# Flamingo block: all scores of the next batch element between the exps, y's statistics over whole rows, and the output in one VectorE operation

**Trace summary.** One profiled execution on the slowest core, in us unless ns is written; L12 is line 12 of the kernel. 1 busy time (PEld: TensorE's weight loads), 2 busy tenths in 40 slices (PEclk: granted clock), 3 DMA queues, 4 the chain that ended last, 5 costly groups with the idle time before them and its releaser, 6 DMA issues.

```text
span 423.4 us, 6175 instructions
## 1 busy us (share of the span) xinstructions
PE 311.8 (74%) x1980; PEld 169.8 (40%) x1994; DVE 305.0 (72%) x712; ACT 248.2 (59%) x360; POOL 213.3 (50%) x387
## 2 busy tenths in 40 slices
PE   0066972676668897598948897598859994979795
PEld 0033530353335553355424553364425642544342
DVE  5679479677895799749984799659971896078432
ACT  1744749297384865467653865467644575477740
POOL 6502430242436744667446644675554755567851
PEclk9999995599696999689986999699977998899999
DMA  5999929901293089312934098305802303030725
GB/s 190 304 238 335 239 76 270 166 1 51 71 178 51 0 176 199 38 38 59 233 82 76 0 192 183 76 0 101 174 19 56 58 20 74 2 76 0 123 53 149
DMA packets 112623, 46.85 MB, mean 111 GB/s; under 512 B 103760, under 2 KB 103760, under 8 KB 112080
## 3 DMA queue, kind: packets, MB, share of 16 engines
q1 hardware_dynamic: 109904, 38.07, 43.7%
q10 hardware_dynamic: 2688, 8.39, 5.5%
HBM read 17.05 MB, written 4.19 MB: 50 GB/s over the span
## 4 chain that ended last, share of the span: by engine, by line
DVE 40%; PE 32%; POOL 10%; issue 6%; ACT 6%; DMA 3%; SPq 2%; ACTq 0%; POOLq 0%; DVEq 0%
PE ps_q L854 10%; DVE neg_max L1132 8%; PE ps_f L928 5%; PE ps_s L838 3%; DVE amax_y L1208 3%; DVE amax_h L1241 3%; POOL pT L531 3%; DVE k_src L1123 3%; PE ps_f L909 3%; DVE bn_y L1181 2%; POOL h_int L486 2%; ACT pT L684 2%; DVE ends_y L1183 2%; DVE ends_y L1182 2%; PE ps_f L868 2%
## 5 line engine op out<-in xcount | busy, mean ns | idle before, releaser
L684 ACT ACTIVATE pT<-ps_s,exp_scale 128x768 f32<-128x768 f32 x64 | 57.8, 903 | 76.7 <-PE ps_s L839 76.1
L1132 DVE TENSOR_REDUCE neg_max<-ps_s 128x3 f32<-128x384 f32 x128 | 66.0, 551 | 46.2 <-PE ps_s L818 46.2
L531 POOL TENSOR_SCALAR_AFFINE_SELECT pT<-pT 128x256 f32<-128x256 f32 x128 | 57.7, 477 | 58.8 <-ACT pT L684 57.6
L854 PE MATMUL ps_q<-pT,v_aug 128*64 128x256 f32 (+1 forms) x512 | 66.0, 386 | 15.0 <-POOL pT L531 14.8
L909 PE MATMUL ps_f<-w_sign,yT 128*128 128x512 f16 x256 | 66.0, 380 | 6.2 <-ACT yT L658 5.6
L670 ACT ACTIVATE h<-ps_f,dq_y 128x512 f32<-128x512 f32 x64 | 43.5, 684 | 34.8 <-PE ps_f L911 24.0
L813 PE MATMUL ps_s<-k_stack,q_stack 96*128 96x128 f16 x128 | 31.3, 245 | 30.2 <-DMA k_stack<-k_src 15.7
L854 PEld LDWEIGHTS ps_q<-pT,v_aug 128*64 128x64 f32 x512 | 35.4, 156 | 42.3 <-POOL pT L531 21.1
L838 PE MATMUL ps_s<-q_stack,k_stack 128*128 128x256 f16 x128 | 34.4, 322 | 22.2 <-ACT pT L684 21.0
L1241 DVE TENSOR_REDUCE amax_h<-h 128x1 f32<-128x1024 f32 x32 | 38.5, 1212 | 8.1 <-ACT h L670 7.9
L818 PE MATMUL ps_s<-mask,ident_b 128*128 128x256 bf16 x128 | 40.4, 315 | 0.0
(11 more groups left out here) (140 smaller groups left out, 661.7 us busy)
## 6 DMA issues: line engine op xcount, KB each, us to landing
x_in<-in_x SPq DMA_DIRECT2D x8, 512.0 KB, 3.8
v_in<-in_ctx SPq DMA_DIRECT2D x8, 512.0 KB, 4.7
out_y<-y_out SPq DMA_DIRECT2D x16, 256.0 KB, 2.3
h<-in_w1T ACTq DMA_DIRECT2D x2, 1024.0 KB, 11.7
h<-in_w2T ACTq DMA_DIRECT2D x2, 1024.0 KB, 8.6
h_int<-in_w1T ACTq DMA_DIRECT2D x1, 1024.0 KB, 6.8
hT<-in_w1T ACTq DMA_DIRECT2D x1, 1024.0 KB, 8.9
h_int<-in_w2T ACTq DMA_DIRECT2D x1, 1024.0 KB, 5.7
```

What stands on the lines that cost most here:

```text
L531: last = pool.affine_select(out=diag, in_=diag, pattern=[[0, 2], [1, P]], compare_op=ALU.is_ge, fill=0.0, base=0, channel_multiplier=-1)
L684: act.activation(pT[p % 4][:], ps_s[0][:, :, 0:CAUSAL], ACT.Exp, scale=exp_scale[n % 2][:]).then_inc(exp_done, 1)
L854: last = pe.matmul(ps_q[p % 2][2 * HD * j:2 * HD * (j + 1), 0, queries], v_aug[:, k, 2 * p + j, :], pT[p % 4][:, j, keys], start=k == 0, s ...
L1132: dve.tensor_reduce(neg_max[:, :, ORDER[i]], score_bank(i)[:, 0:CAUSAL].rearrange("p (s k) -> p s k", k=P), AX.X, ALU.max, negate=True).th ...
```

**Starting point.**

- time, median of 3: 428.97 us (423.67 to 430.34)
- profiled execution: 425.45 us, span 423.4 us
- busy: TensorE, VectorE: 311.8 us (74%), 305.0 us (72%)
- busy: ScalarE, GpSimd: 248.2 us (59%), 213.3 us (50%)
- chain that ended last: VectorE 40%, TensorE 32%, GpSimd 10%
- row maxima (VectorE): 128 of 551 ns
- output add on GpSimd (L515): 12 of 1,265 ns
- output scaling on ScalarE (L700): 12 of 688 ns

**Task.**

```python
# x, ctx: (8, 256, 512) float32; 16 heads of 32; w1 (2048, 512), w2 (512, 2048)
x = x + tanh(g_xattn) * mha(layernorm(x), ctx, ctx)      # causal
x = x + tanh(g_ffn)   * ffn(layernorm(x))

def bit_linear(x, w, b, dim_in):
    x_norm = x / sqrt(mean(x * x) + 1e-6) * dim_in ** -0.5
    scale = 127.0 / clip(max(abs(x_norm), axis=-1), 1e-5)
    x_q = clip(round(x_norm * scale), -128, 127) / scale
    return einsum('bsd,od->bso', x_q, sign(w) * mean(abs(w))) + b

def ffn(x):
    return bit_linear(gelu(bit_linear(x, w1, b1, 512)), w2, b2, 2048)
```

**Patch.** All 16 first scores of element n+1 are made in step n, one pair after each exp's products (in steps 0 and 1 with a lag of four and two places), always in the two banks of `ps_s[1]`. VectorE takes 14 of their maxima there and the last two first thing in step n+1. y's statistics are made over whole rows of 512 at the head of the next step, and its largest |value| by one reduction over the centred rows. The residual's fourth group goes from VectorE to GpSimd. The output is made by one VectorE operation that reads PSUM. The sums of w2 and the scale of each weight are made at other places of steps 0 to 2, and the transposes of q and k are issued in two halves with the loads between them.

```diff
-EARLY = 14
-AHEAD = 10
-LONE = EARLY - 2
+KEYS_AT = 5
 def score_bank(i):
-    return ps_s[1][:, i % 2, :] if i < LONE or i % 4 >= 2 else ps_s[0][:, i % 4, :]
+    return ps_s[1][:, i % 2, :]
 ...
 # GpSimd
-def finish(f, t):
-    pool.wait_ge(down_kept, NT * f + t + 1 + CREDIT)
-    pool.tensor_tensor(y_out[t][:], y_out[t][:], x_mid[f % 3][:, t, :],
-                       ALU.add).then_inc(y_done, 1)
 ...
 # ScalarE
-def keep_down(f, t):
-    act.activation(y_out[t][:], down_bank(f, t), ACT.Copy,
-                   scale=dq_h[f % 2][:, t:t + 1]).then_inc(down_kept, 1)
 ...
 # TensorE, each step
+lag = (4, 2)[n] if n < 2 else 0
+def next_scores(slot):
+    if prep and slot >= lag:
+        scores(n + 1, 2 * (slot - lag))
+        scores(n + 1, 2 * (slot - lag) + 1)
-if attn:
-    scores(n, 10)
-    scores(n, 11)
 if ffn:
     for t in range(NT):
         turn_y(f, t)
+    up(f, 0)
+    up(f, 1)
-if attn:
-    scores(n, 12)
-    scores(n, 13)
 ...
+if attn:
+    turn_max(n)
+if ffn:
+    up(f, 2)
+    if 1 <= f <= alone:
+        down(f - 1, 1, 0)
 ...
 shifted(n, 0)
+next_scores(0)
 shifted(n, 1)
-next_scores(0)
+next_scores(1)
 times_v(n, 0)
 shifted(n, 2)
+next_scores(2)
 times_v(n, 1)
 shifted(n, 3)
-if ffn:
-    down(f, 0, 0)
-next_scores(2)
 turn_back(n, 0)
+next_scores(3)
 times_v(n, 2)
 shifted(n, 4)
 if ffn:
-    down(f, 0, 1)
+    down(f, 0, 0)
 ...
 # VectorE
+def y_stats(n):
+    dve.wait_ge(mid_ready, GROUPS * (n + 1))
+    for t in range(NT):
+        order.mark(dve.bn_stats(bn_y[:, t, :], x_mid[n % 3][:, t, :]))
 ...
 def y_centre(n):
     for t in range(NT):
         order.mark(dve.tensor_scalar(xc[:, t, :], x_mid[n % 3][:, t, :], mv_y[:, t, 0:1],
                                      None, ALU.subtract))
-    order.mark(dve.tensor_tensor(end_y[:, 0], end_y[:, 0], mv_y[:, :, 0], ALU.subtract))
-    order.mark(dve.tensor_tensor(end_y[:, 1], end_y[:, 1], mv_y[:, :, 0], ALU.add))
-    order.wait()
-    order.mark(dve.tensor_tensor(amax_y[:], end_y[:, 0], end_y[:, 1], ALU.max))
+    order.wait()
+    order.mark(dve.tensor_reduce(amax_y[:], xc[:], AX.X, ALU.max, apply_absolute_value=True))
 ...
 def finish(f, t):
-    dve.scalar_tensor_tensor(out=y_out[t][:], in0=ps_s[f - alone][:, t, :],
+    dve.scalar_tensor_tensor(out=y_out[t][:], in0=down_bank(f, t),
 ...
 # VectorE, each step
 if attn:
     row_max(n, 14, 15)
     split_max(n)
 ...
+if y < B:
+    y_stats(y)
+if attn:
+    spread_max(n)
+if y < B:
+    y_centre(y)
+largest_h(f, 0, 0)
+if y < B:
+    y_limit(y)
+largest_h(f, 0, 1)
+if y < B:
+    y_round(y)
+    scale_y(y)
+if 1 <= f <= alone:
+    finish(f - 1, 1)
+round_h(f, 0)
+largest_h(f, 1, 0)
+row_max(n + 1, 0, 1)
+largest_h(f, 1, 1)
+row_max(n + 1, 2, 3)
+k_largest(after)
+row_max(n + 1, 4)
+k_largest_all(after)
+row_max(n + 1, 5)
+stats1(after)
+k_scales(after)
+row_max(n + 1, 6, 7)
+scale_att(n, 0)
+norm1(after)
+row_max(n + 1, 8, 9)
+scale_att(n, 1)
+q_low(after)
+row_max(n + 1, 10, 11)
+scale_att(n, 2)
+round_h(f, 1)
+finish(f, 0)
+row_max(n + 1, 12, 13)
+scale_att(n, 3)
+k_low(after)
```

More of the change, by code:

```diff
@@ L334, in turn, with turn_qk @@
                                        ).then_inc(done[half], 16)
[L336 to L340, removed]
+            def turn_qk(n, half):
+                if half == 0:
+                    if n >= 2:
+                        sp.wait_ge(shifted_ready, PAIRS * (n - 1))
                     for t in range(NT):
-                        if half == 0:
-                            sp.wait_ge(ql_ready, NT * n + t + 1)
-                            sp.wait_ge(qh_ready, NT * n + t + 1)
+                        sp.wait_ge(ql_ready, NT * n + t + 1)
+                        sp.wait_ge(qh_ready, NT * n + t + 1)
                         turn(q_stack[n % 2], q_src, t, half, q_stacked[n % 2])
                     for t in range(NT):
-                        if half == 0:
-                            sp.wait_ge(kl_ready, NT * n + t + 1)
-                            sp.wait_ge(kh_ready, NT * n + t + 1)
+                        sp.wait_ge(kl_ready, NT * n + t + 1)
+                        sp.wait_ge(kh_ready, NT * n + t + 1)
+                        turn(k_stack[n % 2], k_src, t, half, k_stacked[n % 2])
+                else:
+                    for t in range(NT):
+                        turn(q_stack[n % 2], q_src, t, half, q_stacked[n % 2])
+                    for t in range(NT):
                         turn(k_stack[n % 2], k_src, t, half, k_stacked[n % 2])
@@ L383, in _ @@
             sp.wait_ge(src_made, 2)
-            turn_qk(0)
+            turn_qk(0, 0)
+            turn_qk(0, 1)
             for n in steps:
                 f = n - 2
+                if n and n + 1 < B:
+                    turn_qk(n + 1, 0)
                 if n + 2 < B:
@@ L390, in _ @@
                     load_v(n + 2)
+                if n == 0:
+                    turn_qk(1, 0)
                 if n + 1 < B:
-                    turn_qk(n + 1)
+                    turn_qk(n + 1, 1)
                 if n == 0:
@@ L549, in _ @@
                     copy_v(n)
[L550 removed]
+                if 1 <= y < B:
                     gain_of_y(y)
@@ L560, in _ @@
                     rms_back(f, 0)
-                if 1 <= f <= alone:
-                    finish(f - 1, 1)
-                if ffn and not attn:
+                if 1 <= y < B:
+                    split_dq(y)
+                if not attn:
                     rms_gain(f, 1)
@@ L567, in _ @@
                     rms_back(f, 1)
-                if attn:
[L569 to L590, removed]
+                    continue
+                mask_probs(n, 0)
+                mask_probs(n, 1)
+                if n == 1:
+                    gain_of_y(0)
+                mask_probs(n, 2)
+                if ffn:
+                    rms_gain(f, 1)
+                mask_probs(n, 3)
+                if n + 2 < B:
+                    norm1(n + 2)
+                mask_probs(n, 4)
+                add_residual(n, 0)
+                if ffn:
+                    rms_limit(f, 1)
+                    rms_back(f, 1)
+                mask_probs(n, 5)
+                add_residual(n, 1)
                 if n == 1:
                     split_dq(0)
+                mask_probs(n, 6)
+                if ffn:
+                    round_h(f, 1)
+                mask_probs(n, 7)
+                add_residual(n, 2)
+                add_residual(n, 3)
         @engines.scalar
@@ L617, in take_weights, with sum_weights @@
                 act.activation(dst, stage[at], ACT.Sign).then_inc(w_signed, 1)
[L618 to L626, removed]
+            def sum_weights(piece):
+                at = piece % WB
+                if piece:
+                    act.wait_ge(w_summed[(piece - 1) % WB], (piece - 1) // WB + 1)
+                act.activation(junk[:], stage[at], ACT.Abs,
+                               accum_out=mag_part[:, piece // 4, piece % 4:piece % 4 + 1]
+                               ).then_inc(w_summed[at], 1)
+            def take_weights(piece):
+                sign_weights(piece)
+                sum_weights(piece)
             act.wait_ge(x_loaded[0], 16)
@@ L705, in _ @@
             take_weights(0)
+            take_weights(1)
+            act.wait_ge(k_stacked[0][0], STACKED)
+            load_weights(2)
+            load_weights(3)
             q_high(1)
             k_high(1)
[L708 to L712, removed]
             load_weights(4)
+            take_weights(2)
             for n in steps:
@@ L734, in _ @@
                     if not attn:
+                        square(f, 1, 0)
                         square(f, 1, 1)
-                if attn:
[L737 to L768, removed]
@@ new lines, in _ @@
+                if not attn:
+                    continue
+                exp(n, 0)
+                exp(n, 1)
+                exp(n, 2)
+                keep_oT(n, 0)
+                if ffn:
+                    square(f, 1, 0)
+                exp(n, 3)
+                keep_oT(n, 1)
+                if ffn:
+                    square(f, 1, 1)
+                exp(n, 4)
+                keep_oT(n, 2)
+                if n == 1:
+                    sign_weights(5)
+                if n and after < B:
+                    q_high(after)
@@ new lines, in _ @@
+                exp(n, 5)
+                keep_oT(n, 3)
+                if n == 0:
+                    take_weights(3)
+                    for piece in (5, 6, 7):
+                        load_weights(piece)
+                if n == 1:
+                    sum_weights(5)
+                exp(n, 6)
+                keep_oT(n, 4)
+                if n and after < B:
+                    k_high(after)
+                exp(n, 7)
+                keep_oT(n, 5)
+                if n == 1:
+                    sign_weights(6)
@@ L769, in _ @@
+                keep_oT(n, 6)
+                keep_oT(n, 7)
                 if n == 0:
@@ L810, in scores @@
```

(170 more changed lines are left out.)

147 lines of the change are left out of this document (36 added, 111 removed).

**Effect.** Run time went up by 5.9%.

The changed kernel takes 451.08 us (448.3 to 454.81, four runs) against 427.48 us: ratio 1.0589, 95% interval 1.0462 to 1.0716. It is 5.9% slower. The ratio compares only runs in the faster of the chip's two states (three of the four of the kernel before), while the medians are over all runs. The profiled execution took 450.38 us with a span of 448.7.

A forecast was written before the change was run, and what follows sets the result against it. VectorE was taken to order the kernel most, busy 36.7 of a 47.0 us step. Steps 2 to 7 give 21 us, less 2 for the weights' sums and about 1 at the tail: 18 us, 429.0 to 411, range 400 to 430.

The forecast's parts named there:

- 3.5 us gained in each steady step: Steps 2 to 7: 2 us from work and 1.5 us from moved maxima and shorter wait, 21 us in all.
- less work of VectorE: Each steady step: fewer small statistics, minima and maxima on VectorE, taken as 2 us a step.
- maxima moved out of the head: Row maxima 10 to 13 leave the head and fill VectorE's 5.57 us idle stretch; 1.5 us with the shorter wait.
- the end of the weights' sums: Moved from step 1 into the crowded head of step 2, predicted to take back 2 us.
- The rival: TensorE's in-order attention products stand behind VectorE's other work: 1.5 us more per step, 438 us; slower by over 2%: 0.10.
- the 1.4 to 3.7 us of the prediction: VectorE's net saving per step: 1.4 us sure, up to 3.7 with the hold.
- the hold: Head of a step: a 128x2 operation holds VectorE 2.34 us; the change perhaps removes these 2.3 us.
- 1.5 us more on VectorE: Each step: two outputs out of PSUM added to VectorE, 0.75 us each.

**Why the prediction was wrong.**

The prediction was 411 us with a range of 400 to 430; the measured time is 451.08 us against 427.48. It gave slower by over 2% a chance of 0.10.

**The main cause.** The changed order puts all 16 first scores and 14 row maxima between the exps, and behind them, in lists that each engine executes in order, work that other engines wait for. Two places were shown to cost most, each by putting it right alone on top of the repaired start (441.5 us): xn, the normalized x of the element after next, made behind the first scaling of the attention's output, 12.1 us (429.5 us with it ahead); and the last pair of scores ahead of the last turns of the attention's output, 10.0 us (431.5 us with it behind). Both together are worth 18.8 us. A third cost lies outside the steps: two weight loads of 1 MB issued before the last transposes of the first k have landed, 9.6 us (451.1 to 441.5 us with the wait for them back).

**The account.** The output in one VectorE operation, put alone into the kernel before, makes it 11.6 us faster. The early loads cost 9.6 us, xn and the last pair 18.8 us, and 7.3 us remain between the changed kernel with all three put right (422.7 us) and the kernel before with the new output alone (415.4 us): 9.6 + 18.8 + 7.3 - 11.6 = 24.1 us. These are differences along one chain of runs, so that they add up proves nothing; the 0.5 us to the 23.6 measured is the drift of the kernel before between two sets of runs. Where the time lies is seen when the spans of the four profiled executions are cut at the same heads:

| stretch, us | before | output alone | changed | changed, three put right |
|---|---|---|---|---|
| start to the head of step 2 | 111.6 | 111.1 | 122.6 | 107.7 |
| step 2 | 40.4 | 42.6 | 52.2 | 48.1 |
| steps 3 to 7 | 225.5 | 214.2 | 226.4 | 214.5 |
| the rest | 45.9 | 47.2 | 47.4 | 52.0 |

**The step that failed: 3.5 us gained in each steady step.** The prediction took 2 us a step for less work of VectorE and 1.5 for maxima moved out of the head into a stretch of 5.57 us in which VectorE stood idle. By the table, the changed kernel's steps 3 to 7 take 0.9 us more than before although the new output alone takes 11.3 off them: the rest of the change cost about 12.2 us there, 2.4 a step. With the three faults put right it costs 0.3 us in five steps, so even then neither saving shows. Moving six scores a step did make the head cheaper, but the stage to which they went lost as much: with the faults put right the heads of steps 3 to 7 sum to 81.2 us against 90.6 with the output alone, the exps' stages to 133.2 against 123.7. The idle time was a wait for TensorE, and TensorE got six more scores there, each pair behind the maxima of the pair before it. As built, 6.67 us of idle stand in the same stage; about half of it comes from the late xn and the low clock behind it, since 3.21 us are left with xn early. Idle time at a wait is room only if what one moves there does not lengthen what is waited for.

**The work moved into step 2 was priced too low.** The prediction took 2 us for the end of the weights' sums. The head of step 2 now holds 16 products of w2's sums (3.62 us) and two sums of 2.3 us on VectorE, and lasts 18.4 us instead of 15.1, part of it at a lower clock; the whole step is 11.8 us longer, and still 5.5 longer than with the output alone when the three faults are put right. Of the 7.3 us that remain this step holds 5.5; the rest is 0.3 in steps 3 to 7, 4.8 at the end, and 3.4 gained before step 2. No run took the parts of the change in step 2 or at the end apart, so their cause stays open.

**The rival had the mechanism but not the price.** The prediction's strongest way to the other side, products of the attention behind VectorE's other work, is what happened, at 1.5 us a step and 438 us in all. With the two loads late the kernel still took 441.5 us, although the new output pays 11.6 us. What made it larger, in part, is the clock: after the 1.80 us in which TensorE stood for the late exp, eight down products took 3.42 us instead of 1.89 at a granted clock of 0.55, so most of that stretch ran at 1.2 GHz and not at 2.4. This is so in steps 2, 3 and 5, 4.5 us in sum, and with xn early the same products took 1.89 us. In steps 2, 4 and 6 the low clock fell into the head instead (18.4 to 18.7 us at 0.83 to 0.88, where the other heads took 16.2 to 16.4 at 1.00), and with the last pair of scores put behind the last turns all heads ran at 1.00 and were 7.0 us shorter in sum. The same lateness of xn put into the kernel before, where the down products come ahead of it, cost 3.7 us, in heads of 21.1 us at 0.92 instead of 19.6 at 1.00.

**VectorE's work was the wrong measure.** Its busy time fell by 20.2 us, 2.5 us for each of the eight elements and so inside the 1.4 to 3.7 us of the prediction, and the kernel lost 23.6 us. The cleanest pair says the same: with the output alone VectorE is busy 306.9 us and the kernel takes 415.4; in the changed kernel with its three faults put right VectorE is busy 286.1 us and the kernel takes 422.7. VectorE ordered the others by its place in their waits, not by its busy time.

**Most of the hold was not saved.** The prediction counted up to 2.3 us a step for an operation on 128x2 elements that held VectorE. Where GpSimd adds the gated bias at the same time, VectorE still waits, now in another operation. In steps 3, 5 and 7 the two subtractions that make xc take 2.85 us instead of 0.88, and GpSimd's add 3.09 instead of 2.35: 6.0 us in sum. In steps 2, 4 and 6 it is the copies that spread the maxima, 3.6 us in sum. So some 9.6 of the 15.2 us of hold came back. The Trainium skill, SBUF — State Buffer, section "SBUF: two separate sides", says that VectorE and GpSimd share a pair of ports under an exclusive lock: of a GpSimd operation and a VectorE operation that needs this pair, the one that starts second is blocked for the whole of the other. The trace agrees for the operations named, the smallest of 128x2 elements (2.34 us beside the add, 0.16 alone); two maxima over 1,024 columns beside such an add in step 8 were not lengthened (1.22 and 1.21 us), so not every VectorE operation is held.

**The start was not looked at.** The change issues two weight loads earlier, behind a wait for a part of the first k's transposes only, and the prediction had no term for that. In the trace the two last transposes took 13.03 us with the loads beside them and 2.73 us before. With the loads issued at 28.5 us instead of 24.5 the same pair takes 2.72 us. The Trainium skill, DMA: Bandwidth & Descriptors, section "Queues, rings and completion order", says that the queues of SyncE and ScalarE are served by the same 16 DMA engines, which go round them packet by packet. The trace agrees in that the loads, issued by ScalarE, delayed the transposes, issued by SyncE.

**The output was priced on the wrong engine.** It was entered only as 1.5 us more on VectorE. Its worth is what it takes from GpSimd: an add of 1,265 ns that stood, in steps 3 to 7, between the rounding of h and the masks of the first probabilities, while exps were already done. With it gone the masks followed the first exp by 2.5 us instead of 3.75. It also takes 12 operations of 688 ns from ScalarE; no run told the two reliefs apart. It is the one part of the change that was shown to pay, 11.6 us with this output alone in the kernel before.

**What to carry to other kernels.**

When a change moves calls between in-order lists, follow for each moved call what stands behind it and who waits for that, before counting busy time: xn one call later on VectorE, with its root a gain and a mask later on GpSimd, cost 12 us, and six scores a step moved into a stage with idle time saved nothing even with the faults put right. Take a change of many parts to the chip part by part: here one part took 11.6 us off, inside a whole that lost 23.6. Compare step by step, not the mean of a step: here step 2 lost 11.8 us and steps 3 to 7 0.9. And look at loads issued near a transfer that a first stage waits for, however small their line in the diff.

**What was not expected of the hardware.**

- Two 1 MB loads beside a pair of DMA transposes stretched the pair from 2.7 to 13.0 us, and the landing of one transpose of k from a median of 3.2 to 12.7 us; the loads themselves landed in 11.3 and 14.3 us, against 6.8 and 8.9 before.
- A wait of 1.80 us of TensorE was followed by 3.4 us of products at a granted clock of 0.55 in one order, and a wait of 2.10 us by 8.5 us at 1.00 in another, where the clock fell in the next head instead (0.92 over 21.1 us). The length of one wait alone does not tell the clock behind it.
- Moving one pair of scores behind the last two turns of a stage took the granted clock of the heads of steps 2, 4 and 6 from 0.83 to 0.88 up to 1.00, 2.5 us in step 4's head.
- An output of 128x512 with a scale and a residual takes 744 ns on VectorE out of PSUM, against 688 ns on ScalarE plus 1,265 ns on GpSimd.
